# Attention on picked keys with one operand of most products in PSUM, keys in threes, two heads' scores together

## The diff under test

In `first_attention` units go in pairs of heads over the same queries, and PE issues both heads' scores at every second step, one in the upper and one in the lower 64 rows, into two banks. It then waits for the exponential of the unit two steps back.

In `pairwise_attention`:

- A new SBUF tile `prod` holds three keys side by side as the innermost dimension, 17 threes of 64 columns. Products write it, and `got` is no longer written over. Sums over keys read runs of three.
- Three PSUM banks, `beside`, hold the exponentials of the first 13 threes (`near`), the query, the peak, the mask of the diagonal (`across`), the totals and their reciprocals. The exponentials of the last four threes (`last`) lie in SBUF.
- Sums of dims, value products and totals are split into more instructions, and the similarities of odd tiles lie in a buffer that held raw weights.
- In every fourth slot DVE makes six first-layer rows and ACT two.
- `between` has another table of slots: rounds at 2, 3, 5, 9, 10, 11 and 15, the key product at 4, the value products at 14 and 0.
- The half of `got` is free once the last values are weighed.

The diff, cut to its core:

```diff
-                if s < END:
+                if s < END and s % 2 == 0:
                     b, u = divmod(s, UNITS)
-                    h, q = divmod(u, TB)
-                    if s >= 3:
-                        pe.wait_ge(exped, s - 2)
+                    h, q = unit(u)
+                    if s >= 2:
+                        pe.wait_ge(exped, s - 1)
...
+                    for e in range(2):
+                        half = slice(e * HD0, (e + 1) * HD0)
+                        pe.matmul(scores[:, (s + e) % 3, :], qk[half, b % 2, h // 2, q * P:(q + 1) * P],
+                                  qk[half, b % 2, 2 + h // 2, :], start=True, stop=True).then_inc(scored, 1)
...
-    ON_VECTOR, ON_SCALAR = ((0, 1, 2), (4, 5)), ((3,), (6, 7))
+    ON_SCALAR = 3 * (((3,), (6, 7)),) + (((3,), (7,)),)
+    ON_VECTOR = 3 * (((0, 1, 2), (4, 5)),) + (((0, 1, 2), (4, 5, 6)),)
...
+        prod = sb("prod", [P, THREES, KW, 3])
+        last = k.blank[:, 0:384].rearrange("p (t e h) -> p t e h", t=THREES - NEAR, e=3)
...
+        beside = local.enter_context(nc.psum_tensor("sbeside", [P, 3 * 512], F32))
+        near = beside[:, 0:NEAR * WIDE].rearrange("p (t h e) -> p t h e", t=NEAR, e=3)
...
-                        pool.wait_ge(attend, (n - 2) * ATTEND + MIXED)
+                        pool.wait_ge(attend, (n - 2) * ATTEND + USED)
...
         def weigh_keys(ve, n):
+            ve.tensor_copy(query, k.q[:, n, :]).then_inc(attend, 1)
             for r in range(ROUNDS):
                 ve.wait_ge(gathered[n % 2][r], 16 * COUNTS[r] * (n // 2 + 1))
-            ve.tensor_tensor(keys(n), keys(n), over_keys(k.q[:, n, :], KW), ALU.mult).then_inc(attend, 1)
+            ve.wait_ge(attend, n * ATTEND + ASKED)
+            ve.tensor_tensor(by_key(prod[:, :, :, :]), threes(n, 0, wide=KW), over_keys(query, KW), ALU.mult).then_inc(attend, 1)
...
-            ve.tensor_reduce(peak[:, :], by_head, AX.X, ALU.max).then_inc(attend, 1)
+            ve.tensor_reduce(peak, by_head(scores), AX.XY, ALU.max).then_inc(attend, 1)
...
-        def weigh_values(ve, n):
-            by_dim = values(n).rearrange("p k (d h) -> p k d h", d=HD1)
-            ve.tensor_tensor(by_dim, by_dim, score[:, :, :].unsqueeze(2).broadcast_to([P, KEEP, HD1, HEADS1]),
+        def weigh_values(ve, n, d):
+            half = slice(d * HEADS1, (d + 1) * HEADS1)
+            ve.tensor_tensor(by_key(prod[:, 0:NEAR, half, :]), threes(n, KW + half.start, 0, NEAR), by_key(near),
                              ALU.mult).then_inc(attend, 1)
...
-            ve.tensor_reduce(mixed[:, :], values(n).rearrange("p k n -> p n k"), AX.X, ALU.add).then_inc(attend, 1)
+            ve.tensor_reduce(mixed, by_head(prod[:, :, :, :]), AX.XY, ALU.add).then_inc(attend, 1)
...
+        ROUND_AT = (2, 3, 5, 9, 10, 11, 15)
```

More of the change, by code:

```diff
@@ L241, in first_attention, with unit @@
         W = k.w0
+        def unit(u):
+            pair, within = divmod(u, 2 * TB)
+            q, e = divmod(within, 2)
+            return 2 * pair + e, q
         def mixes(slot):
@@ L1257, in add_up @@
+            ve.tensor_tensor(scores, scores, peak.unsqueeze(1).unsqueeze(3).broadcast_to([P, THREES, HEADS1, 3]),
+                             ALU.subtract).then_inc(attend, 1)
         def add_up(ve, n):
-            ve.wait_ge(exped, n + 1)
-            ve.tensor_reduce(total[:, :], by_head, AX.X, ALU.add).then_inc(attend, 1)
-            ve.wait_ge(attend, n * ATTEND + 5)
-            ve.reciprocal(inv[:, :], total[:, :]).then_inc(attend, 1)
-        def weigh_values(ve, n):
-            by_dim = values(n).rearrange("p k (d h) -> p k d h", d=HD1)
-            ve.tensor_tensor(by_dim, by_dim, score[:, :, :].unsqueeze(2).broadcast_to([P, KEEP, HD1, HEADS1]),
-                             ALU.mult).then_inc(attend, 1)
+            ve.wait_ge(exped, 2 * n + 2)
@@ new lines, in add_up, with weigh_last_values @@
+            ve.tensor_reduce(total, by_head(near), AX.XY, ALU.add).then_inc(attend, 1)
+            ve.tensor_reduce(rest, last.rearrange("p t e h -> p h t e"), AX.XY, ALU.add).then_inc(attend, 1)
+        def weigh_values(ve, n, d):
+            half = slice(d * HEADS1, (d + 1) * HEADS1)
+            ve.tensor_tensor(by_key(prod[:, 0:NEAR, half, :]), threes(n, KW + half.start, 0, NEAR), by_key(near),
+                             ALU.mult).then_inc(attend, 1)
+        def weigh_last_values(ve, n):
+            both = lambda a: a.rearrange("p t e (d h) -> p t e d h", d=HD1)
+            ve.tensor_tensor(both(by_key(prod[:, NEAR:THREES, :, :])), both(threes(n, KW, NEAR, THREES, KW)),
+                             last.unsqueeze(3).broadcast_to([P, THREES - NEAR, 3, HD1, HEADS1]),
+                             ALU.mult).then_inc(attend, 1)
+            ve.wait_ge(attend, n * ATTEND + TOTALLED)
+            ve.tensor_tensor(total, total, rest, ALU.add).then_inc(attend, 1)
+            ve.wait_ge(attend, n * ATTEND + JOINED)
+            ve.reciprocal(inv, total).then_inc(attend, 1)
@@ new lines, in pairwise_attention, with between @@
+        ROUND_AT = (2, 3, 5, 9, 10, 11, 15)
+        def between(ve, n, u, late):
+            values_of, keys_of, found = n - 3, n - 2, n - 1
+            if 0 <= values_of < TILES:
+                if u == 0 and not late:
+                    weigh_values(ve, values_of, 1)
+                elif u == 0:
+                    weigh_last_values(ve, values_of)
+                elif u == 1 and not late:
+                    mix_values(ve, values_of)
+                elif u == 2 and not late:
+                    normalise(ve, values_of)
@@ new lines, in between @@
+            if 0 <= keys_of < TILES:
+                if u == 4 and late:
+                    weigh_keys(ve, keys_of)
+                elif u == 6:
+                    add_dims(ve, keys_of, int(late))
+                elif u == 7 and late:
+                    find_peak(ve, keys_of)
+                elif u == 8 and late:
+                    take_peak_off(ve, keys_of)
+                elif u == 13 and late:
+                    add_up(ve, keys_of)
+                elif u == 14 and late:
+                    weigh_values(ve, keys_of, 0)
@@ L1317, in _ @@
-                    if n < TILES:
-                        first_layer(ve, n * STEPS + u, ON_VECTOR[1][0])
-                    between(ve, n, u)
-                    if n < TILES:
-                        first_layer(ve, n * STEPS + u, ON_VECTOR[1][1])
+                    first, second = ON_VECTOR[u % len(ON_VECTOR)] if n < TILES else ((), ())
+                    for j in first:
+                        first_layer(ve, n * STEPS + u, j)
+                    between(ve, n, u, False)
+                    for j in second[:1]:
+                        first_layer(ve, n * STEPS + u, j)
@@ L1322, in _ @@
+                    between(ve, n, u, True)
+                    for j in second[1:]:
+                        first_layer(ve, n * STEPS + u, j)
             ve.wait_ge(attend, TILES * ATTEND)
```

127 lines of the change are left out of this document (56 added, 71 removed).

## The program it belongs to

```python
h = jnp.einsum('bsd,fd->bsf', xn, W1)
pair = jax.nn.relu(h[:, :, None, :] - h[:, None, :, :] + b1)       # 512 x 512 pairs, 128 features
pair = jax.nn.relu(jnp.einsum('bijf,gf->bijg', pair, W2) + b2)     # 64 features
sim = jnp.einsum('bijg,og->bijo', pair, W3)[..., 0] + b3[0]
sim = sim.at[:, diag, diag].set(0.0)
_, top_idx = jax.lax.top_k(sim, k_sparse)                          # 51 keys of 512
...
scores = jnp.einsum('bhid,bhjd->bhij', q, k) / math.sqrt(HEAD_DIM) # 32 heads, HEAD_DIM 2
attn = jax.nn.softmax(scores + mask[:, None, :, :], axis=-1)
ao = jnp.einsum('bhij,bhjd->bhid', attn, v)
```

## Where the time went without the edit

| | us |
|---|---|
| three runs, median | 2091.67 |
| lowest, highest | 2086.42, 2092.28 |
| the profiled execution | 2091.8 |
| its span, first to last instruction | 2090.0 |
| first attention, about | 31 to 213 |
| search stage, about | 678 to 2028 |

### Profiler output for the unedited kernel

How to read it: one execution, slowest core, us unless ns; L and a number is a source line. 1 busy time by engine, 2 the same in 40 slices (tenths; PEclk the granted TensorE clock), 3 DMA queues, 4 the chain that set the end, 5 groups by cost and what they waited for, 6 DMA issues and landing times. The chain is left out here.

```text
span 2090.0 us, 34828 instructions
## 1 busy us (share of the span) xinstructions
PE 1664.5 (80%) x13143; PEld 680.4 (33%) x13143; DVE 1452.1 (69%) x2776; ACT 1260.5 (60%) x1755; POOL 1253.6 (60%) x1107
## 2 busy tenths in 40 slices
PE   6999687888205999999989889889889889984016
PEld 3444454666104333332222223223223223221014
DVE  4555542333347566998988988889989889986656
ACT  3555301332002999999879779779879779873001
POOL 0000067665562037888888888878877887887721
PEclk9999889999657999999999999999999999997556
DMA  8300133999430001111111111111111111111101
GB/s 281 126 1 1 32 102 125 323 353 324 135 90 21 1 22 50 42 43 44 41 45 42 43 45 42 44 45 44 43 44 45 44 44 44 43 43 49 46 18 41
DMA packets 98263, 157.35 MB, mean 75 GB/s; under 512 B 23088, under 2 KB 66224, under 8 KB 98096
## 3 DMA queue, kind: packets, MB, share of 16 engines
q0 software_dynamic: 40448, 95.49, 15.7%
q1 hardware_dynamic: 40240, 42.85, 6.1%
q10 hardware_dynamic: 17408, 16.78, 2.4%
HBM read 109.94 MB, written 45.09 MB: 74 GB/s over the span
## 5 line engine op out<-in xcount | busy, mean ns | idle before, releaser
L1208 POOL DMA_INDIRECT sgot<-kv_rows,sat x816 | 993.1, 1217 | 350.1 <-issue 245.1
L1376 PE MATMUL spre<-sunit,w2t 128*32 128x512 f32 x8192 | 958.3, 604 | 94.3 <-DVE sunit L1217 89.0
L1335 ACT ACTIVATE sunit<-spre,b 128x1024 f32<-128x1024 f32 x512 | 570.5, 1114 | 170.3 <-PE spre L1376 168.5
L1217 DVE TENSOR_SCALAR sunit<-hneg,hplus 128x512 f32<-128x512 f32 x1280 | 543.6, 487 | 56.2 <-PE spre L1376 53.5
L1329 ACT ACTIVATE sunit<-hneg,hplus 128x512 f32<-128x512 f32 x768 | 521.4, 713 | 0.6 <-PEq L1015 0.6
L1376 PEld LDWEIGHTS spre<-sunit,w2t 128*32 128x32 f32 x8192 | 284.5, 111 | 715.7 <-issue 513.4
L1386 PE MATMUL ssims<-sunit,bands 128*32 128x512 f32 x2048 | 274.3, 603 | 0.4 <-ACT sunit L1335 0.4
L1243 DVE TENSOR_TENSOR sgot<-sgot,q 128x3264 f32<-128x3264 f32 x16 | 56.9, 3558 | 175.7 <-DMA sgot<-kv_rows,sat 175.7
L587 POOL MEMSET ebefore<- 128x128 f32 x1 | 0.2, 205 | 223.0 <-POOLq L221 223.0
L1386 PEld LDWEIGHTS ssims<-sunit,bands 128*32 128x32 f32 x2048 | 73.1, 113 | 156.0 <-issue 153.5
L807 ACT ACTIVATE epxt<-ebank 128x512 f32<-128x512 f32 x64 | 38.2, 597 | 114.4 <-DVE eyout L776 94.2
(11 more groups left out here) (238 smaller groups left out, 1724.4 us busy)
## 6 DMA issues: line engine op xcount, KB each, us to landing
slot_rows<-blank SPq DMA_DIRECT2D x4, 4096.0 KB, 26.7
ewgu<-gate_up SPq DMA_DIRECT2D x128, 128.0 KB, 4.5
exin<-slot_rows POOLq DMA_DIRECT2D x64, 256.0 KB, 5.9
slot_out<-eyout ACTq DMA_DIRECT2D x64, 256.0 KB, 5.2
sgot<-kv_rows,sat POOLq DMA_INDIRECT x816, 2.8
x<-L_attn_x SPq DMA_DIRECT2D x4, 512.0 KB, 5.8
out<-ftmp SPq DMA_DIRECT2D x4, 512.0 KB, 3.2
slot_rows<-erows,eslot POOLq DMA_INDIRECT x64, 2.4
```

What stands on the lines that cost most here:

```text
L1208: pool.indirect_dma_start(out=got[:, n % 2, key, :], out_offset=None, in_=k.kv_rows[:, :], in_offset=bass.IndirectOffsetOnAxis(ap=at[:, n ...
L1217: ve.tensor_scalar(out, a, c, 0.0, ALU.add, ALU.max).then_inc(on_vector, 1)
L1335: act.activation(unit2[:, t % 2, 2 * h:2 * h + 2, :], pre[:, h, :, :], ACT.Relu, bias=b2[:, 0:1]).then_inc(hidden, 1)
L1376: mm = pe.matmul(pre[32 * g:32 * g + 32, h, c % 2, :], k.w2t[:, 32 * (g % 2):32 * (g % 2) + 32], unit1[:, t % R, 2 * c + g // 2, :], start ...
```

## On the chip

New time over old: 0.9496, so faster.

The changed kernel takes 1986.44 us (median of four runs, 1971.59 to 1989.22), the kernel before, run beside it, 2089.05: a ratio of 0.9496, 95% interval 0.9444 to 0.9548, so about 5% faster. The forecast was 1967 in a range of 1935 to 2045.

The account below looks back on a forecast made before the run. GpSimd's gathers, held by DVE products, were taken to set the 79.1 us search tile. From 2091.8 us, -86 (13 tiles at 72.5), -11, -3, +2 and -27 gave 1967 us; own range 1945 to 1995, 8-in-10 range 1935 to 2045.

Parts of the forecast that it names:

- The hold and its release: Search stage: DVE products of two SBUF operands hold GpSimd's gathers; one operand in PSUM frees them, tile 79.1 to 72.5 us.
- GpSimd's 71.1 us a tile: Search stage: GpSimd's need after the change, 69.2 us for gathers without products plus 1.0, 0.6 and 0.3.
- DVE's 72.2: Search stage: DVE's time a tile after the change, 69.0 - 23.6 + 25.1 + 1.7, ends 66.8 and 78.8, taken as next bound.
- the signs named for being right: Gathers 1.05 to 1.10 us, key product not waiting, tiles 71 to 74, PE waiting 2 to 4, first attention 27 shorter.
- DVE's products: Search stage: the new products and sums cost DVE 25.1 us a tile, ends 19.7 and 31.7, against 23.6 before.
- rival 2: Search stage: writing every third word is dear, DVE sets 77 to 79 us a tile, about 2040 us; chance 0.15.
- Rival 1: Search stage: strides cost little, DVE at 67 to 70 us, GpSimd sets 71.1 a tile, about 1949 us; chance 0.2.
- The moved row: Search stage: one first-layer row in 32 goes from ACT to DVE, four a tile, +1.7 us on DVE, 0.3 on GpSimd.
- The margin: Search stage: gathers end 1 to 2 slots (4.5 us each) before the key product, so DVE does not wait.
- the first gather: Start of the search stage: the first round right behind the diagonal's clearing starts gathers about 3 us earlier.
- the pair: First attention: two heads' scores together, 32 pairs at 1.05 to 1.25 us instead of 2.10; taken -27 us, ends 15 and 34.
- The last two tiles: End of the search stage: their gathers, without rows but with two held products each (3.4 + 2.4 us), save 11 us.

Follow-up runs that it names:

- e2_sbuf: The changed kernel with every product's second operand back in SBUF, layout, slots and rows kept: 2115.3 us, ratio 1.011 to the kernel before.
- e3_query: The kernel before with only a copy of the query put in PSUM for the key product: 2049.8 us, ratio 0.9807 to the kernel before.
- e5_fewer: The changed kernel without the last three of 51 gathers in every tile from the third on (three keys wrong): 1933.4 us, tile 70.3 us.
- e1_pairs: The kernel before with only the changed kernel's first attention, two heads' scores as a pair: 2064.4 us, ratio 0.9878 to the kernel before.

## Afterwards

### Why the prediction was right, and where not

**The hold and its release** were right, and are shown twice (e2_sbuf +129 us, e3_query -40). What the Trainium skill, SBUF — State Buffer, section Who interferes with whom, infers, that a tensor_tensor leaves GpSimd's DMA alone, does not hold here, 4.44 against 0.94 us; its rule in the same place, that a DVE instruction with two SBUF inputs contends with a GpSimd instruction that reads SBUF, fits.

**The wrong step is GpSimd's 71.1 us a tile**: it was 74.2, and as DVE's 72.2 was an overestimate too, GpSimd stayed the bound. The step took the rows' holds from the first tile, 51 x (1.052 - 0.944) = 5.5 us, and added 0.3 for four more rows and 1.6 for the products left in SBUF, 7.4 in all; measured are 10.6. The term that was mis-sized is the rows': 8.3 us a tile for 5.8, while the products left cost 2.2 for 1.6. The trace of before held the sign of it: its tiles 1 to 13 lost 7.5 us each beside rows, the first tile 5.5. Why the first tile lost less is not shown. DVE was less busy there (48.7 of 68.9 us, later 904.1 of 1028.8), but in the changed kernel's first tile it was no busier (52.2 of 72.2 us), and the gathers lost 8.8. One tile's sum is uncertain by 3 us, as these first tiles show.

GpSimd's 3.1 us over the estimate, less the 1.4 by which the prediction's tile of 72.5 already lay above it, are 1.7 us a tile and 22 us over 13 tiles, which is what the total missed in the profiled run (1989.2 against 1967); the other misses of the table, +8 and -8, cancel. That the time fell within the forecast's own range (1945 to 1995) with the wrong engine as the bound is in part luck: 72.5 lay between a DVE taken too slow and a GpSimd taken too fast. Of the signs named for being right, gathers of 1.05 to 1.10 us (1.151) and a key product without a wait did not come, and tiles of 71 to 74 us just not (74.2).

**DVE's products** came out at 22.8 us (taken 25.1, low 19.7). The write at every third word was right: (4.708 - 0.158)/3264 = 1.39 ns, taken 1.43. The Trainium skill, Vector Engine (DVE) Microarchitecture Reference, section 5.2, has 2.50 for single words 24 apart; by the trace that does not carry over to a step of three words, so rival 2 is out. The value products took 1.50 ns (taken 1.82), so the PSUM operand's step adds little; the reductions over runs of three 1.07 (taken 1.30), near the 1.04 of contiguous work. With this, DVE's tile adds up to 69.0 - 23.6 + 22.8 + 1.7 = 69.9, and e5_fewer has it at 70.3 at most. Rival 1 was thus right on DVE, and wrong, like the forecast, on GpSimd.

**The moved row** was costed at 1.7 us of DVE in DVE's tile and 0.3 in GpSimd's. DVE was not the bound, yet undoing it gave 26 us, by way of the gathers, whose holds fell by 1.8 us a tile. How much of that is the rows' number is open: four more rows cost nothing, and a fill of 16 words gave 11 us.

**The key product does wait** in seven of eight tiles, 3 us on average. The point was set at GpSimd needing 8 us more than reckoned; it needed 3. The margin was counted for tiles that DVE sets. With GpSimd as the bound the gathers fall behind DVE tile by tile until DVE waits (0.2 us at the first key product, 2.7 and 3.7 at the next two), whatever the margin at the start. In the trace DVE also comes to that product 1.3 slots ahead of TensorE, which the prediction's slots leave out.

**The small terms**: the first gather (-3.5 for -3) and the pair (-29.9 in the profile, -26 in e1_pairs, for -27) were right, the pair at the low end of its length and the stage giving a little back. The last two tiles gave 6 for 11: the last but one, now less late, has 59 rows beside its gathers where 41 stood, and takes 73.6 us for 73.0 before; the last one gave 6.6. The tail behind the last gather shrank instead of growing, by 1.3 us in the chain of products (26.1, now 24.8) and by as much behind it.

### What to carry to other kernels

Where one engine's indirect DMAs set the pace, look in the timeline for what stands beside its long ones, and free them before anything is rescheduled: moving one small operand into PSUM was worth 40 us here, while three reorderings of the same work were worth nothing or less. One tile is too small a sample for such holds: beside rows the first lost 5.5 us, the next thirteen 7.5 each. And a transfer of work to an engine that is not the bound can still cost, through what it does to the one that is.

### What the runs showed of the hardware

A gather waits for a DVE product of two SBUF operands to end, and passes beside one that has an operand in PSUM (0.94 us). Held by the product of the earlier trace rows, it ends 0.91 us after it, so nearly all of its 0.94 us is still to do then; held by a run of first-layer rows, it ends 0.12 us after the run. Beside such a run it often slips in and takes 1.25 to 1.28 us, but now and then the whole run. The Trainium skill, SBUF — State Buffer, section Who interferes with whom, has a tensor_scalar in its two-port mode lock GpSimd out for one instruction; the trace shows a gather kept out over eight in a row (3.26 us beside rows of 0.40 each). What decides between slipping in and waiting was not settled: neither the runs' length nor the rows' number does, and the place in the row where the gather begins does in part (63 of 391 against 4 of 792). Two products of 64 rows on the two halves of TensorE take together the 1.05 us of one.
